# Attention softmax: row maxima turned by a transposing DMA instead of TensorE and VectorE

## The chip, the cores and the metric

One core of one Trainium2 chip runs the whole program in one launch. The metric is the device time of one execution in microseconds, the median over several executions. Before the change it is 1306.86 us (three runs, 1306.70 to 1306.88).

## What is computed

`x` is (4, 1024, 128): 4 batches, 1024 tokens, width 128. There are 16 heads of 64.

```
n    = layernorm(x)
q, k, v = n @ Wq, n @ Wkv                    # 16 heads of 64
dots = q k^T * 64**-0.5 + bias[head, bucket(j - i)]
out  = softmax(dots) v ; out @ Wo + bo
x    = x + layernorm(that)
x    = x + layernorm(real(ifft(fft(layernorm(x)) @ w)) + bias)
```

The softmax subtracts from each row of `dots` something close to the row's maximum. This case is about how that maximum gets from where it is computed to where it is subtracted.

## The kernel before, in words

A **unit** is one head of one batch; there are 64, two to an iteration (a pair of heads), 32 iterations. A unit has 8 tiles. For each unit the scores are made twice.

- **Pass 1** (`pe_pass1`, L844, turn '1'): scores with queries in the partitions, 128 queries by 1024 keys, in f16 from the high parts alone. VectorE adds the bias and takes the row's maximum in one custom instruction with a read of its accumulator behind it (`dve_rowmax`, L1085, turn 'R'), into one column of `mcol`. After 8 tiles `mcol` holds 128 x 8 maxima: query in the partition, tile in the column.
- **The turn of the maxima** (turn 'm'): pass 2 wants them along the free axis of one partition. TensorE transposes `mcol` (`pe_max`, L888) into the PSUM bank `aux`; VectorE makes `SHIFT - max` of it in f16 (`dve_max`, L1117, `mrow`, 8 x 128); SyncE's queue copies that into one row of the operand `q2` (`sp_mrow`, L819).
- **Pass 2** (`pe_pass2`, L862, turn '2'): scores again, now transposed (keys in the partitions) and in two f16 parts. The spare rows of `k2`/`q2` carry the far bias and, in row 0 or 64, one times `SHIFT - max`. VectorE adds the bias near the diagonal (`dve_near`, L1097, turn 'N'), ScalarE takes the exponential (`act_exp`, L963, 'E'), and splits it in f16 high (`act_high`, L980, 'H') and, on GpSimd, low parts (`pool_low`, L1041, 'L').
- **Values** (`pe_values`, L877 to L879, turn 'V'): P times V, with 3 matmuls for each of 8 key tiles.
- The projections of the next pair (q/k 'q', v 'v'), the output of the last one ('t', 'y') and the token jobs ('x', 'z') go through the one PSUM bank `aux`. Its users take turns in a fixed sequence, `AUX`, by the semaphores `aux_done` and `aux_free`; the turn 'm' is one of them.

**The order of the work** is written out by hand: a string for each engine (L50 to L59), one letter a turn, repeated every iteration of 16 tiles, with the index at which each letter starts in `..._FIRST`. `turns` walks it. Pass 1 runs 11 tiles ahead of pass 2. In `PE_ORDER` the turn 'm' stands twice: for the odd unit behind a 'V' and ahead of '11', for the even unit between two '2'. The engines meet in semaphores alone, and each engine works strictly in its order, SyncE's queue too (`SP_ORDER`, 'TTWQKmmOX': two tables of the bias, the near table, q, k with the far rows, two rows of maxima, results, tokens).

What the first pass 2 tile of unit `u` waits for on TensorE:

```python
if tile == 0:
    pe.wait_ge(mrow_in, 16 * (u + 1))
    pe.wait_ge(low_in[u // 2 % 2], 16 * 6 * (u // 4 + 1))
```

The front (`sp_first`, `pool_first`, `pe_first`, `act_first`, `dve_first`) loads the weights, norms the first batch and makes the first pair's operands. There SyncE's queue issues, ahead of the first row of maxima, the tokens of the other three batches, `wos`, `fb`, `bob` and four writes of `far_d`.

## Time and profile before

| | |
|---|---|
| median of 3 runs | 1306.86 us |
| the profiled execution's own time | 1305.8 us |
| its span, first to last instruction | 1304.0 us |
| TensorE busy | 1256.6 us, 96% |
| ScalarE busy | 1188.2 us, 91% |
| VectorE busy | 1142.8 us, 88% |
| GpSimd busy | 1143.5 us, 88% |
| mean granted TensorE clock | 0.991 |

The span is what the profile's rows cover; 1.8 us lie around it. Overlapped matmuls count once in TensorE's busy time, so it tells that the engine has work in flight, not how fast it gets through it; the distance from one matmul's start to the next tells that. Times in rows are from the span's start.

### The profile page before, as it was taken

What the parts mean: (1) busy time and instruction counts of PE and PEld (TensorE: products, weight loads), DVE (VectorE), ACT (ScalarE), POOL (GpSimd) and SP (SyncE); (2) the same over time, 40 slices, a digit from 0 to 9 for tenths busy, and PEclk for the clock granted to TensorE, in tenths of its full rate; (3) what the DMA queues carried; (4) which work ended last, traced back from release to release, by engine and by line L of the source; (5) the groups of instructions that cost most, each with busy time, mean ns of one, the idle gap of its engine ahead of it and who ended that gap; (6) DMA issues with size and microseconds to landing.
All of it is one profiled execution on the core that took longest, in us unless ns stands there. A gap on an engine that the chain in (4) does not pass through costs nothing.

```text
span 1304.0 us, 42360 instructions
## 1 busy us (share of the span) xinstructions
PE 1256.6 (96%) x17494; PEld 809.8 (62%) x17494; DVE 1142.8 (88%) x2935; ACT 1188.2 (91%) x1473; POOL 1143.5 (88%) x686
## 2 busy tenths in 40 slices
PE   4699999999999999999999999999999999999996
PEld 2255666666666666666666666666666666666665
DVE  6888999989889889888889898988998998988865
ACT  5699999999999999988999999999899999998895
POOL 8399999988888999898899899998899899988893
PEclk9899999999999999999999999999999999999999
DMA  6732223332223333213333322333222343321301
GB/s 182 203 94 62 59 70 95 94 95 67 64 60 95 110 95 88 64 49 84 95 95 90 93 72 62 95 94 94 66 70 54 95 127 95 87 71 46 81 18 34
DMA packets 69793, 109.65 MB, mean 84 GB/s; under 512 B 11008, under 2 KB 33536, under 8 KB 69600
## 3 DMA queue, kind: packets, MB, share of 16 engines
q1 hardware_dynamic: 68960, 106.08, 30.3%
q8 instruction: 138, 2.26, 0.7%
q10 hardware_dynamic: 640, 0.86, 0.3%
q14 instruction: 55, 0.45, 0.1%
HBM read 53.06 MB, written 3.24 MB: 43 GB/s over the span
## 4 chain that ended last, share of the span: by engine, by line
PE 79%; ACT 9%; issue 4%; DVE 3%; POOL 2%; SPq 2%; DMA 1%; DVEq 0%; ACTq 0%
PE st L862 19%; PE pre L862 10%; PE pv L877 9%; PE pv L879 8%; PE pv L878 8%; PE aux L902 6%; PE st L844 6%; PE aux L932 4%; ACT P L963 4%; PE pre L844 3%; ACT PP L980 3%; PE aux L923 2%; POOL PP L1041 2%; PE aux L913 1%; ACT ys L1014 1%
## 5 line engine op out<-in xcount | busy, mean ns | idle before, releaser
L1041 POOL TENSOR_TENSOR PP<-P,PP 128x1024 f16<-128x1024 f32 x504 | 1061.3, 2138 | 126.2 <-ACT PP L980 123.6
L980 ACT ACTIVATE PP<-P 128x1024 f16<-128x1024 f32 x504 | 516.7, 1054 | 1.0
L1085 DVE CUSTOM_DVE_ANT_0 st<-st,toep 128x1024 f32<-128x1024 f32 x342 | 421.6, 1246 | 9.1 <-issue 7.4
L877 PEld LDWEIGHTS pv<-V,PP 128*128 128x128 f16 x4032 | 372.0, 99 | 87.6 <-issue 61.6
L877 PE MATMUL pv<-V,PP 128*128 128x65 f16 x4032 | 411.0, 193 | 1.4 <-POOL PP L1041 1.3
L878 PE MATMUL pv<-V,PP 128*128 128x64 f16 x4032 | 409.8, 193 | 0.0
L879 PE MATMUL pv<-V,PP 128*128 128x65 f16 x4032 | 408.7, 195 | 0.0
L878 PEld LDWEIGHTS pv<-V,PP 128*128 128x128 f16 x4032 | 373.7, 97 | 24.6
L879 PEld LDWEIGHTS pv<-V,PP 128*128 128x128 f16 x4032 | 374.0, 97 | 0.0
L963 ACT ACTIVATE P<-st 128x1024 f32<-128x1024 f32 x336 | 341.6, 1025 | 26.5 <-DVE st L1097 22.6
L862 PE MATMUL st<-q,k 128*128 128x512 f16 x1364 | 341.5, 380 | 4.9 <-ACT P L963 3.2
L1085 DVE CUSTOM_DVE_ANT_0 pre<-pre,toep 128x1024 f32<-128x1024 f32 x170 | 212.0, 1247 | 5.1 <-issue 4.4
L862 PEld LDWEIGHTS st<-q,k 128*128 128x128 f16 x1364 | 122.0, 98 | 146.2 <-ACT P L963 13.1
L1097 DVE TENSOR_TENSOR st<-st,near 128x308 f32<-128x308 f32 (+1 forms) x341 | 160.2, 470 | 27.6 <-PE st L862 24.5
L963 ACT ACTIVATE P<-pre 128x1024 f32<-128x1024 f32 x168 | 172.2, 1025 | 12.4 <-DVE pre L1097 9.7
L862 PE MATMUL pre<-q,k 128*128 128x512 f16 x684 | 176.0, 380 | 2.8 <-ACT P L963 1.7
L844 PE MATMUL st<-k,q 64*128 64x512 f16 x684 | 123.7, 389 | 8.2 <-DVE mcol L1085 4.6
L1125 DVE SCALAR_TENSOR_TENSOR loT<-aux,hiT 128x512 f16<-128x512 f32 x124 | 85.4, 688 | 31.5 <-ACT hiT L987 27.9
L862 PEld LDWEIGHTS pre<-q,k 128*128 128x128 f16 x684 | 60.9, 98 | 74.0 <-ACT P L963 7.0
L1097 DVE TENSOR_TENSOR pre<-pre,near 128x308 f32<-128x308 f32 (+1 forms) x171 | 80.3, 470 | 15.0 <-PE pre L862 13.5
L987 ACT ACTIVATE hiT<-aux 128x512 f16<-128x512 f32 x124 | 73.7, 594 | 14.5 <-PE aux L902 11.6
L932 PEld LDWEIGHTS aux<-wos,OT 128*128 128x128 f32 x496 | 62.5, 191 | 15.0 <-ACT OT L1001 10.7
(188 smaller groups left out, 1379.7 us busy)
## 6 DMA issues: line engine op xcount, KB each, us to landing
toep<-brow_d SPq DMA_DIRECT2D x64, 480.0 KB, 4.6
q<-hiT SPq DMA_DIRECT2D x128, 128.0 KB, 2.4
k<-hiT SPq DMA_DIRECT2D x124, 128.0 KB, 2.3
near<-erow_d SPq DMA_DIRECT2D x64, 154.0 KB, 4.3
q<-loT SPq DMA_DIRECT2D x64, 128.0 KB, 2.4
k<-loT SPq DMA_DIRECT2D x64, 128.0 KB, 2.4
k<-far_d SPq DMA_DIRECT2D x62, 64.0 KB, 2.0
ys<-L_attn_x SPq DMA_DIRECT2D x7, 512.0 KB, 5.8
```

The costliest lines, as they stand in the source:

```text
L844: last = nc.tensor.matmul(dst[:, 512 * half:512 * half + 512], high[rows, u % 4, 128 * tile:128 * tile + 128], k1[rows, u % 4, 512 * half: ...
L862: last = nc.tensor.matmul(dst[:, 512 * half:512 * half + 512], kk[:, u % 4, 128 * tile:128 * tile + 128], qq[:, u % 4, 512 * half:512 * ha ...
L877: nc.tensor.matmul(acc, PP[:, u % 2, j, 0, part], v[:, DH:2 * DH + 1], start=(j == 0), stop=False)
L878: nc.tensor.matmul(acc[:, 0:DH], PP[:, u % 2, j, 0, part], v[:, 0:DH], start=False, stop=False)
L879: last = nc.tensor.matmul(acc, PP[:, u % 2, j, 1, part], v[:, DH:2 * DH + 1], start=False, stop=(j == NT - 1))
L932: last = nc.tensor.matmul(aux[:, 128 * g:128 * g + 128], OT[:, 128 * g:128 * g + 128], wos[:, s // 2 % PAIRS, :], start=True, stop=True)
L963: nc.scalar.activation(P32[:, a % RING, :], scores(('2', a))[:, :], ACT.Exp).then_inc(exp_done, 1)
L980: nc.scalar.activation(PP[:, u % 2, j, 0, :], P32[:, a % RING, :], ACT.Copy).then_inc(ph_done, 1)
L1041: nc.gpsimd.tensor_tensor(PP[:, u % 2, j, 1, :], P32[:, a % RING, :], PP[:, u % 2, j, 0, :], ALU.subtract).then_inc(lo_done, 1)
L1085: nc.vector.tensor_tensor_reduce(out=banks[:, :], in0=banks[:, :], in1=toep[:, u % 3, 128 * tile:128 * tile + N], scale=1.0, scalar=-3.0e3 ...
L1097: nc.vector.tensor_tensor(banks[:, lo:hi], banks[:, lo:hi], near[:, u % 4, lo - first:hi - first], ALU.add).then_inc(near_done, 1)
L1125: nc.vector.scalar_tensor_tensor(out=loT[:, which, part], in0=aux[:, :], scalar=(QSCALE, KSCALE)[which] / WSCALE, in1=hiT[:, which, part], ...
```

## The change

`mcol` becomes f16, 2 x 128 columns, set to zero once (the memset counts up `mcol_free`); 8 of the 128 columns of a half are written. The row-maximum instruction gives the negated maximum (scale -1, min). The turns 'm' of TensorE and VectorE are gone, and with them their two places in the `aux` sequence. SyncE's queue issues in place of the one copy a transposing DMA of 128 x 128 f16 from `mcol` to `mturn`, waits until it has landed, and then copies 8 of its rows into the row of `q2`. The constant `SHIFT` no longer goes with the maximum: `q2`'s spare rows are set to `SHIFT`, and the ones of `k2` are two rows in place of one. In the front, two of the four copies of k go from ScalarE's queue to SyncE's; the first turn of the maxima stands ahead of the `far_d` writes; `wos`, `fb`, `bob` and the last batch's tokens are loaded behind unit 1's maxima.

```diff
-PE_ORDER = '11Vq222qVV11q2V2xV12VV22Vm11Vv11VV222v12V11zVVt12y11Vt2y12m2qV'
+PE_ORDER = '11Vq222qVV11q2V2xV12VV22V11Vv11VV222v12V11zVVt12y11Vt2y122qV'
-DVE_ORDER = 'RNqRRNqNNqGRqNRNsNRGNxNmRRRRNvNGNRvNRzRRNyRRNyGmN'
+DVE_ORDER = 'RNqRRNqNNqGRqNRNsNRGNxNRRRRNvNGNRvNRzRRNyRRNyGN'
...
-        mcol = sb("mcol", [128, 2, NT], f32)
+        mcol = sb("mcol", [128, 2, 128], f16)
+        mturn = sb("mturn", [128, 2, 128], f16)
...
+        def sp_maxima(sp, u):
+            a = 0 if u % 2 == 0 else 64
+            sp.wait_ge(rowmax_done, NT * (u + 1))
+            wait(sp, mrow_in, 16 * (u - 1))
+            sp.dma_start_transpose(mturn[:, u % 2:u % 2 + 1, :], mcol[:, u % 2, :]).then_inc(mturn_in, 16)
+            sp.wait_ge(mturn_in, 16 * (u + 1))
+            sp.dma_start(q2[a:a + 1, u % 4, :], mturn[0:NT, u % 2, :]).then_inc(mrow_in, 16)
...
+            sp.wait_ge(high0_done, 2)
+            for dst, src in ((k1[A, 1], hiT[Bh, 1]), (k1[Bh, 1], hiT[Bh, 1])):
+                sp.dma_start(dst, src).then_inc(k_in, 16)
...
-            for b, landed in ((1, x1_in), (2, x2_in), (3, x3_in)):
+            for b, landed in ((1, x1_in), (2, x2_in)):
                 sp.dma_start(ys[:, of(b), :], xv[:, of(b), :]).then_inc(landed, 16)
-            sp.dma_start(wos[:, :, :], wo.rearrange("(a p) n -> p a n", p=128)).then_inc(wos_in, 16)
-            sp.dma_start(fb[:, :], fbias.rearrange("(a n) -> a n", a=1).to_broadcast([128, D])).then_inc(fb_in, 16)
-            sp.dma_start(bob[:, :], bo.rearrange("(a n) -> a n", a=1).to_broadcast([128, D])).then_inc(fb_in, 16)
+            sp_maxima(sp, 0)
...
+        def sp_later(sp):
+            sp.dma_start(wos[:, :, :], wo.rearrange("(a p) n -> p a n", p=128)).then_inc(wos_in, 16)
+            sp.dma_start(fb[:, :], fbias.rearrange("(a n) -> a n", a=1).to_broadcast([128, D])).then_inc(fb_in, 16)
+            sp.dma_start(bob[:, :], bo.rearrange("(a n) -> a n", a=1).to_broadcast([128, D])).then_inc(fb_in, 16)
+            sp.dma_start(ys[:, of(3), :], xv[:, of(3), :]).then_inc(x3_in, 16)
...
-                nc.gpsimd.memset(q2[a:a + 32, i, :], 0.0).then_inc(zeroed, 1)
+                nc.gpsimd.memset(q2[a:a + 32, i, :], SHIFT).then_inc(zeroed, 1)
...
-                nc.gpsimd.memset(k2[a:a + 1, i, :], 1.0).then_inc(zeroed, 1)
+                nc.gpsimd.memset(k2[a:a + 2, i, :], 1.0).then_inc(zeroed, 1)
...
-            for dst, src in ((k1[A, 0], hiT[A, 1]), (k1[Bh, 0], hiT[A, 1]), (k1[A, 1], hiT[Bh, 1]), (k1[Bh, 1], hiT[Bh, 1])):
+            for dst, src in ((k1[A, 0], hiT[A, 1]), (k1[Bh, 0], hiT[A, 1])):
                 act.dma_start(dst, src).then_inc(k_in, 16)
...
-            def pe_max(pe, u):
-                ...
-                nc.tensor.transpose(aux[0:NT, 0:128], mcol[:, u % 2, :], ident).then_inc(aux_done, 1)
...
+                    wait(dve, mturn_in, 16 * (u - 1))
+                    dve.wait_ge(mcol_free, 1)
...
-                                               scale=1.0, scalar=-3.0e38, op0=ALU.add, op1=ALU.max,
+                                               scale=-1.0, scalar=3.0e38, op0=ALU.add, op1=ALU.min,
...
-            def dve_max(dve, u):
-                dve.wait_ge(aux_done, AUX['m', u] + 1)
-                wait(dve, mrow_in, 16 * u)
-                nc.vector.tensor_scalar(mrow[:, :], aux[0:NT, 0:128], -1.0, SHIFT, ALU.mult, ALU.add).then_inc(aux_free, 1)
```

`sp_later` is called behind `sp_maxima(sp, 1)`. The sums over `wos`, `bob` and `fb` (`dve_sums_of`), which stood behind the turns 'm' 2 and 4 of VectorE, stand behind its row maxima 24 and 40.

**How the instructions move.** TensorE in the middle of the program, where an odd unit's turn 'm' stands between the last matmuls of a 'V' and two pass 1 tiles; before:

```order
L877 MATMUL pv<-V,PP 128x65
L878 MATMUL pv<-V,PP 128x64
L879 MATMUL pv<-V,PP 128x65
L888 MATMUL aux<-identity,mcol 8x128 [waits rowmax_done,aux_free]
L844 MATMUL st<-k,q 128x512 [waits exp_done,k_in,q_in]
L844 MATMUL st<-k,q 128x512
L844 MATMUL pre<-k,q 128x512 [waits exp_done]
```

and now (pass 1 is L854, the values L887 to L889):

```order
L887 MATMUL pv<-V,PP 128x65
L888 MATMUL pv<-V,PP 128x64
L889 MATMUL pv<-V,PP 128x65
L854 MATMUL st<-k,q 128x512 [waits exp_done,k_in,q_in]
L854 MATMUL st<-k,q 128x512
L854 MATMUL pre<-k,q 128x512 [waits exp_done]
```

The transpose is gone from between them and nothing takes its place.

SyncE's queue over one iteration, before:

```order
L796 DMA k<-hiT 64x1024 x3
L798 DMA k<-loT 64x1024 x2
L313 DMA k<-far_d 32x1024 x2
L819 DMA q<-mrow 1x8x128 [waits aux_free] x2
L771 DMA toep<-brow_d 128x1920 [waits rowmax_done] x2
L778 DMA near<-erow_d 128x308 [waits near_done]
```

and now:

```order
L812 DMA k<-hiT 64x1024 x3
L814 DMA k<-loT 64x1024 x2
L328 DMA k<-far_d 32x1024 x2
L272 DMA_TRANSPOSE mturn<-mcol 128x1x128 [waits mrow_in,rowmax_done]
L274 DMA q<-mturn 1x8x128 [waits mturn_in]
L272 DMA_TRANSPOSE mturn<-mcol 128x1x128 [waits mrow_in,rowmax_done]
L274 DMA q<-mturn 1x8x128 [waits mturn_in]
```

Each copy into the row of `q2` has become two DMAs with a wait of the queue on the first one's landing; the first no longer waits for VectorE's turn on `aux` but for the row maxima themselves.

VectorE in the front, behind the first ten row maxima, before:

```order
L1085 ISA st,mcol<-st,toep 128x1024
L1085 ISA mcol 128x1
L1117 TENSOR_SCALAR mrow<-aux 8x128 [waits aux_done]
L1083 MEMSET gate 128x1 [waits pre_done]
L1085 ISA st,mcol<-st,toep 128x1024
L1085 ISA mcol 128x1
L1125 SCALAR_TENSOR_TENSOR loT<-aux,hiT 128x512 [waits low_in0,hi_done]
```

and now:

```order
L1090 ISA st,mcol<-st,toep 128x1024
L1090 ISA mcol 128x1
L1088 MEMSET gate 128x1 [waits pre_done]
L1090 ISA st,mcol<-st,toep 128x1024
L1090 ISA mcol 128x1
L1125 SCALAR_TENSOR_TENSOR loT<-aux,hiT 128x512 [waits low_in0,hi_done]
```

The scaled copy of the turned maxima no longer stands between the row maxima.

## Rows read from the trace of the kernel before

**Rows 1.** One iteration: length, busy us of PE, PEld, DVE, ACT, POOL (x instructions)

```profile
678.00:716.20 38.20, 38.20 (x543) 24.72 (x542) 34.76 (x93) 36.59 (x46) 34.98 (x19) 1.00 0.29 78
```

**Rows 2.** Waits of TensorE from 110 to 1257 us: us, times, longest

```profile
PE st L862 <- ACT P L963: 2.4, 10, 0.4
PE pre L862 <- ACT P L963: 1.2, 5, 0.3
PE st L844 <- DVE mcol L1085: 0.4, 1, 0.4
```

**Rows 3.** Timeline of GpSimd behind the front

```profile
52.71 16.85 POOL L1041 TENSOR_TENSOR PP<-P,PP 128x1024 f16<-128x1024 f32 x8 [23.70 <-ACT PP L980]
...
102.68 8.50 POOL L1041 TENSOR_TENSOR PP<-P,PP 128x1024 f16<-128x1024 f32 x4
```

**Rows 4.** The chain that ended last, the front's part (start, us, what)

```profile
42.58 4.01 DMA q<-mrow
```

**Rows 5.** Timeline of TensorE (start, us): odd turn, same spot without it, even turn

```profile
602.45 0.20 PE L879 MATMUL pv<-V,PP 128*128 128x65 f16 x1
602.48 0.27 PE L888 MATMUL aux<-identity,mcol 128*8 128x128 f32 x1
602.68 0.39 PE L844 MATMUL st<-k,q 64*128 64x512 f16 x2
...
597.19 0.20 PE L879 MATMUL pv<-V,PP 128*128 128x65 f16 x1
597.32 0.39 PE L844 MATMUL st<-k,q 64*128 64x512 f16 x2
...
583.21 0.27 PE L888 MATMUL aux<-identity,mcol 128*8 128x128 f32 x1
583.32 1.03 PE L862 MATMUL pre<-q,k 128*128 128x512 f16 x4
```

**Rows 6.** The turn's instructions from 110 us on: ns min/median/max, first and last start

```profile
L888 PE MATMUL aux<-identity,mcol x60: 271/272/273, 118.9 to 1258.5; 128*8 128x128 f32 x60
L1117 DVE TENSOR_SCALAR mrow<-aux x59: 278/279/280, 119.2 to 1241.8; 8x128 f16<-8x128 f32 x59
```

**Rows 7.** Timeline: an odd unit's last maximum and first pass 2 tile, then an even one's

```profile
599.37 1.05 SPq L313 DMA_DIRECT2D k<-far_d  x2
600.30 0.14 DVE L1085 DVE_READ_ACCUMULATOR2_ANT mcol<- 128x1 f32 x1
606.77 0.59 PE L862 MATMUL pre<-q,k 128*128 128x512 f16 x2
...
577.73 0.14 DVE L1085 DVE_READ_ACCUMULATOR2_ANT mcol<- 128x1 f32 x1
587.58 0.59 PE L862 MATMUL pre<-q,k 128*128 128x512 f16 x2
```

**Rows 8.** DMA issues by line: KB each, median us from issue to landing

```profile
near<-erow_d SPq DMA_DIRECT2D x64, 154.0 KB, 4.3
k<-far_d SPq DMA_DIRECT2D x62, 64.0 KB, 2.0
far_d<-PP SPq DMA_DIRECT2D x4, 256.0 KB, 5.0
```

**Rows 9.** The front's timeline, ScalarE's queue, VectorE and SyncE's queue

```profile
22.19 2.64 ACTq L418 DMA_DIRECT2D k<-hiT  x4
38.51 0.14 DVE L1085 DVE_READ_ACCUMULATOR2_ANT mcol<- 128x1 f32 x1
40.87 0.27 DVE L1117 TENSOR_SCALAR mrow<-aux 8x128 f16<-8x128 f32 x1
42.23 0.13 DVE L1085 DVE_READ_ACCUMULATOR2_ANT mcol<- 128x1 f32 x1
47.78 0.39 DVE L1097 TENSOR_TENSOR st<-st,near 128x218 f32<-128x218 f32 x1 [1.36 <-PE st L862]
```

**Rows 10.** A wait of TensorE between 20 and 110 us: us, times, longest

```profile
PE aux L902 <- DVE mrow L1117: 1.6, 1, 1.6
```

More of the change, by code:

```diff
@@ L129, in turns @@
                 yield what, index
-AUX_TURNS = [turn for turn in turns(PE_ORDER, PE_FIRST) if turn[0] in 'qvtymxz']
+AUX_TURNS = [turn for turn in turns(PE_ORDER, PE_FIRST) if turn[0] in 'qvtyxz']
 AUX_TURNS += [(what, 2 * ITERS - 4 + half) for half in range(2) for what in 'ty']
@@ L315, in pool_first @@
         def pool_first(pool):
+            nc.gpsimd.memset(mcol[:, :, :], 0.0).then_inc(mcol_free, 1)
             nc.gpsimd.memset(lst[:, 0, 60:61], EPS).then_inc(eps_ready, 1)
@@ L814, in sp_result @@
                 sp.dma_start(outv[:, of(b), :], ys[:, of(b), :]).then_inc(result_out[b], 16)
-            def sp_mrow(sp, u):
-                a = 0 if u % 2 == 0 else 64
-                sp.wait_ge(aux_free, AUX['m', u] + 1)
-                sp.dma_start(q2[a:a + 1, u % 4, :], mrow[:, :]).then_inc(mrow_in, 16)
             def pe_scores_free(pe, turn):
@@ L881, in pe_values @@
                     last.then_inc(pv_done, 1)
-            def pe_max(pe, u):
-                wait(pe, aux_free, AUX['m', u])
-                if u == 0:
-                    pe.wait_ge(m_copied, 1)
-                pe.wait_ge(rowmax_done, NT * (u + 1))
-                nc.tensor.transpose(aux[0:NT, 0:128], mcol[:, u % 2, :], ident).then_inc(aux_done, 1)
             def pe_project_qk(pe, s):
@@ L1211, in _ @@
                         sp_result(sp, index)
-                    else:
-                        sp_mrow(sp, index)
+                    elif index > 0:
+                        sp_maxima(sp, index)
+                        if index == 1:
+                            sp_later(sp)
                 sp.wait_ge(aux_free, AUX['z', ENDED[2] + 5] + 1)
@@ L1228, in _ @@
                         pe_values(pe, index)
-                    elif what == 'm':
-                        pe_max(pe, index)
                     elif what == 'q':
@@ L1289, in _ @@
                         dve_values(dve, index)
-                    elif what == 'm':
-                        dve_max(dve, index)
-                        if index in (2, 4):
-                            dve_sums_of(dve, index // 2 - 1)
                     elif what == 'q':
```

9 lines of the change are left out of this document (5 added, 4 removed).

## The prediction

> **What bounds the kernel now.** I first read the busy time of one iteration in the middle of the program [rows 1]. The reader is to see that TensorE has work in flight in all of its 38.20 us, VectorE in 34.76, ScalarE in 36.59 and GpSimd in 34.98. So the others have 1.6 to 3.4 us to spare in each iteration. The waits of TensorE from 110 to 1257 us [rows 2] say the same more sharply: 4.0 us in 1147. There TensorE's own stream of instructions sets the time, and a microsecond taken from that stream is a microsecond gained. Before 110 us it is otherwise. GpSimd waits 23.7 us for its first tile, which comes at 52.71, and is then at work until 102.68 + 8.50 = 111.2 [rows 3]: here the end is set by when the first tile of probabilities comes, and that by when the first row of maxima has landed [rows 4].
>
> **The turn on TensorE.** Busy TensorE overstates an instruction, so I take starts. The transpose is shown with 272 ns [rows 6], but its place in the stream is smaller. In an odd unit the step from L879 over it to L844 is 602.68 - 602.45 = 0.23 us; the same step without it is 597.32 - 597.19 = 0.13 [rows 5]. In an even unit the next matmul starts 583.32 - 583.21 = 0.11 us after it, and nothing else is moved. Both say 0.11 us (0.10 to 0.11), and 60 of them lie behind 110 us [rows 6]: 60 x 0.11 = **6.6 us gained**.
>
> **The turn on VectorE and the `aux` bank.** 59 times 0.278 us leave VectorE there [rows 6], and no turn on `aux` is shared with it. VectorE has 3.4 us to spare in the iteration [rows 1] and TensorE waited 0.4 us for it [rows 2], so I put this at nothing; its upper bound is the 4.0 us of all TensorE's waits. The row maximum itself changes its scale, its comparison and the type of its result; I put that at nothing too. Should each cost more, 16 of them in an iteration are hidden until each costs 3.4 / 16 = 0.2 us more.
>
> **The new way of the maxima.** In an odd unit the last maximum is there at 600.30 + 0.14 = 600.44 and TensorE starts the unit's pass 2 at 606.77: 6.33 us; in an even unit 577.87 to 587.58, 9.71 us [rows 7]. The 30 odd units from 3 to 61 have the same distance within 0.02. With the transpose gone from between, 6.22 and 9.6 are left. In this time must go: the queue's wake-up (0.05, an estimate), the transposing DMA, another 0.05, and the copy of 2 KB. SyncE's queue is free in time: it issues the last far rows until 599.37 + 1.05 = 600.42 [rows 7]. No row shows a transposing DMA. The nearest are plain ones [rows 8]: the shortest with a landing moves 64 KB in 2.0 us, and 154 KB take 4.3. I take 2.0 for the transpose (32 KB), since it is nearest in size, and 2.0 for the copy, which is smaller still: 4.1 us, hidden in 6.22 with 2.1 to spare. At the upper end, 4.3, it is 6.4: 0.18 us late in each of 30 odd units, 5.4 us lost. Below 2.0 nothing is gained. Behind the queue's wait stand `toep` and `near` of later units; before, they stood behind the wait for VectorE's turn, which came after the same maximum, so little comes later. What is late next would be pass 2 of the odd unit, not the even one.
>
> At this place stands a rule against the change. The Trainium skill (VectorE: DVE Perf Modes, the three transpose paths, and its rules for authors) says to transpose 128 x 128 on TensorE where PSUM will do, with 390 ns there and 1309 ns by DMA. The trace agrees that TensorE's is cheap: 272 ns, of which the stream feels 0.11. By the page's 1309 ns on top of a whole plain DMA's 2.0, the chain would be an estimated 5.4 us, still inside 6.22, and the sum would be the same; by the rule alone the change would be a loss.
>
> **The front.** (a) ScalarE issued four copies of k in 2.64 us [rows 9]; now two, and SyncE's queue, idle then, two. k lands and ScalarE comes to its next work 1.3 us sooner, and VectorE's first maxima with it. (b) The first unit's last maximum is there at 38.65, but VectorE's turn comes at 40.87 behind two more maxima, SyncE's queue is busy with loads, `wos` and `far_d`, issues the row at 42.58, and it lands 4.01 us later, at 46.59, behind what is in flight [rows 4, 9]. Now: 38.65 - 1.3 + 4.1 = 41.5. (c) Then VectorE is the next to be late. The first near tile starts at 47.78 after 1.36 us of idling [rows 9]. So its work ahead of that ends at 47.78 - 1.36 = 46.42, and with 1.3 us and the turn's 0.27 gone at 44.85. A part of its waiting ahead goes too, since TensorE waited 1.6 us with the first q projection for VectorE's turn on `aux` [rows 10]; I count 0.55 of it (an estimate, a third), which makes 44.3. So near and with it GpSimd's first tile come 47.8 - 44.3 = **3.5 us** sooner, and what follows until 111 us is GpSimd's own work, unchanged: the 3.5 us stay. Bounds: nothing, if another operand turns out late; 46.6 - 41.5 = 5.1, if only the row's landing counts. The `far_d` writes now follow the row; they are wanted only by the second pair's far rows, behind that pair's k in the same queue. `wos` is wanted by VectorE some 15 us after its new place. The zeroing of `mcol` lies in GpSimd's 23.7 idle us.
>
> **Sum.** The profiled execution has 1305.8 us: 1305.8 - 6.6 - 3.5 = 1295.7. The median of the runs shown, 1306.86, is 1.06 above it: **1296.8 us**.
>
> **Rivals.**
> 1. *The transposing DMA is slow.* Nothing in the trace excludes it, since no row shows one. It decides from the point where it eats the gain: (6.6 + about 2 of the front) / 30 = 0.29 us late in each odd unit, which is a transposing DMA of 6.22 + 0.29 - 2.1 = 4.4 us. With 5.0, as `far_d` writes of 256 KB take [rows 8], the odd units are 0.88 late, 26 us: 1306.9 - 6.6 - 2 + 26 = 1324 us. The waits would be TensorE's, at the first pass 2 tile of odd units alone. Against it: 32 KB is a small transfer. The Trainium skill's rule above points to this side. Chance 0.18.
> 2. *It is late by little* (a transposing DMA of 4.1 to 4.3 us, the other end of the bounds): 1297 + 5.4 = 1302, and 1306 if the front gives nothing as well. Chance 0.08.
> 3. *TensorE's gain turns into waits for ScalarE.* ScalarE is busy 36.59 of 38.20 us, and TensorE's waits are nearly all for it [rows 1, 2]. If the freed 0.2 us an iteration went there, the front alone would be left: 1303.4. Against it: 1.6 us to spare. Chance 0.06.
> 4. *The change doesn't do what it says*: the row maximum gets another, longer form. From 0.2 us each VectorE bounds; at twice its length the time would be over 1500. Chance 0.02.
>
> **How the numbers follow.** The forecast has 0.66, with its own range from 1292 (the front's upper bound and VectorE's relief) to 1300.3 (nothing in the front). To hold 8 in 10 the range also takes in rivals 2 and 3: 1292 to 1306. About 0.2% (2.6 us) is what a measurement of this kernel can tell from no change, so faster means below 1304.3: 0.66 + 0.06 + 0.05 of rival 2 = 0.77; the same: 0.05; slower: rival 1, 0.16, and rival 4: 0.18.
>
> **What would show it.** Right: the step from L889 to L854 at the turn's old place is 0.13; iterations of 38.0 us in place of 38.2 or 38.4; TensorE's waits from 110 us on still about 4 us and none for a DMA; the transposing DMA landed within 4 us of its issue; GpSimd's first tile at about 49.2; VectorE's row maxima as long as before. Wrong: waits of TensorE's pass 2 for `mturn` or for the row of `q2`, 30 times; or iterations as long as before with waits for ScalarE; or a first tile of GpSimd that has not moved.

## The result, and the profile after

The changed kernel takes **1300.0 us** (median of 6 runs, 1299.56 to 1301.06) against 1306.87 us before (6 runs on the same chip, 1306.65 to 1307.39). The ratio is 0.9946, with a 95% interval from 0.9935 to 0.9957: 6.9 us less, where 10.1 had been predicted. The profiled execution took 1301.06 us, the slowest of its six, with a span of 1299.3 us; the profiled one of the kernel before took 1305.8, 1.1 us less than its median, so the two profiles differ by 4.7 us only.

**The steady state.** The same iteration as in [rows 1], found by its matmuls (length, busy us of PE, PEld, DVE, ACT, POOL):

```profile
672.91:710.92 38.01, 37.92 (x541) 24.68 (x540) 34.15 (x85) 36.29 (x45) 34.96 (x18) 1.00 0.32 83
```

It is 38.01 us long where it was 38.20: 0.19 less, and two turns at 0.11 would have been 0.22. The place of the odd turn, in the timeline of TensorE after:

```profile
599.52 0.20 PE L889 MATMUL pv<-V,PP 128*128 128x65 f16 x1
599.65 0.39 PE L854 MATMUL st<-k,q 64*128 64x512 f16 x2
```

The step from the last of these matmuls to the next tile of pass 1 is 0.13 us, where [rows 5] had 0.23 with the turn between. TensorE's waits from 110 to 1252 us, after:

```profile
PE st L872 <- ACT P L966: 3.0, 9, 0.5
PE pre L872 <- ACT P L966: 1.7, 5, 0.5
PE st L854 <- DVE mcol L1090: 0.2, 1, 0.2
```

No DMA stands here, so the new way of the maxima is hidden from TensorE in the steady state (behind 1252 us the last unit's pass 2 waits 0.2 us for its row, once). But TensorE's waits for ScalarE have grown from 3.6 us [rows 2] to 4.7.

**The transposing DMA**, all instructions on its tile, after (ns min/median/max, first and last start), and its landing:

```profile
L272 SPq DMA_TRANSPOSE mturn<-mcol x64: 1105/1120/2155, 37.0 to 1251.5; - x64
L274 SPq DMA_DIRECT2D q<-mturn x64: 629/704/771, 40.7 to 1253.8; - x64
...
DMA to landing us min/median/max: 2.3/2.3/4.2
```

VectorE has a new wait, too, since it may write `mcol` again only when that has been turned. VectorE's waits from 110 to 1257 us, after:

```profile
DVE gate L1088 <- DMA mturn<-mcol: 3.0, 4, 0.8
```

The prediction did not name it; it is VectorE's idle time, and no wait of TensorE's for VectorE grew with it.

In its last line the transposing DMA takes 2.3 us at best and 4.2 at worst, to the prediction's 2.0. An even and an odd unit, after; these answer to [rows 7]. VectorE's timeline, the last maxima:

```profile
574.91 0.14 DVE L1090 DVE_READ_ACCUMULATOR2_ANT mcol<- 128x1 f16 x1
...
597.38 0.14 DVE L1090 DVE_READ_ACCUMULATOR2_ANT mcol<- 128x1 f16 x1
```

SyncE's queue:

```profile
575.09 1.12 SPq L272 DMA_TRANSPOSE mturn<-mcol  x1
578.66 0.68 SPq L274 DMA_DIRECT2D q<-mturn  x1
...
597.55 1.12 SPq L272 DMA_TRANSPOSE mturn<-mcol  x1
599.86 0.71 SPq L274 DMA_DIRECT2D q<-mturn  x1
```

TensorE, the first tiles of pass 2:

```profile
584.65 0.59 PE L872 MATMUL pre<-q,k 128*128 128x512 f16 x2
...
603.75 0.81 PE L872 MATMUL pre<-q,k 128*128 128x512 f16 x3
```

From the end of the last maximum to pass 2 it is 603.75 - 597.52 = 6.23 us in the odd unit and 584.65 - 575.05 = 9.60 in the even one, as the prediction had it (6.22 and 9.6). The copy is issued 2.31 us after the transposing DMA in the odd one here, 3.57 in the even one.

**The front.** SyncE's queue after, which answers to [rows 4], and VectorE's first near tile, which answers to the last of [rows 9]:

```profile
37.03 1.20 SPq L272 DMA_TRANSPOSE mturn<-mcol  x1
40.68 0.77 SPq L274 DMA_DIRECT2D q<-mturn  x1
41.59 2.89 SPq L314 DMA_DIRECT2D far_d<-PP  x4
...
52.13 2.52 SPq L812 DMA_DIRECT2D k<-hiT  x4
```

```profile
44.52 0.39 DVE L1102 TENSOR_TENSOR st<-st,near 128x218 f32<-128x218 f32 x1 [1.00 <-PE st L872]
```

The first transposing DMA took not 2.3 but 40.68 - 37.03 = 3.65 us here (2.39 in the second profile of the same program, below). The first near tile came at 44.52 instead of 47.78, 3.26 us sooner (predicted 3.5). But GpSimd's timeline after tells that less of it arrived:

```profile
50.49 16.83 POOL L1044 TENSOR_TENSOR PP<-P,PP 128x1024 f16<-128x1024 f32 x8 [21.27 <-ACT PP L983]
69.12 2.13 POOL L1044 TENSOR_TENSOR PP<-P,PP 128x1024 f16<-128x1024 f32 x1 [1.80 <-ACT PP L983]
...
88.58 10.52 POOL L1044 TENSOR_TENSOR PP<-P,PP 128x1024 f16<-128x1024 f32 x5 [0.66 <-ACT PP L983]
...
101.92 8.49 POOL L1044 TENSOR_TENSOR PP<-P,PP 128x1024 f16<-128x1024 f32 x4
```

Its first tile comes 2.22 us sooner than in [rows 3], its last group in the front 0.76 us sooner, and in between it waits 1.80 + 0.66 us, where before it waited 0.66 + 0.31; the prediction had counted this time as GpSimd's own work, unchanged. Two causes stand in the waits of TensorE from 20 to 110 us, after (`L854` is pass 1, `L872` pass 2):

```profile
PE st L854 <- DMA k<-hiT: 1.3, 1, 1.3
...
PE st L872 <- DMA q<-mturn: 0.9, 1, 0.9
```

The k of the second pair is issued behind the row and behind `far_d`, at 52.13, and TensorE waits 1.3 us for it. Unit 1's row is 0.9 us late (0.6 in the second profile). A third cause is the clock. TensorE's granted clock is 0.5 (1.2 GHz) from 25.9 to 46.4 us, where before it was so from 27.8 to 44.9. The stretch from 26 to 47 us after (length, busy us of the engines, granted clock third from the end):

```profile
26.00:47.00 21.00, 14.52 (x44) 3.61 (x45) 18.06 (x44) 11.62 (x13) 3.21 (x2) 0.51 0.71 172
```

Of the first unit's pass 2, TensorE's timeline after has

```profile
42.52 1.89 PE L872 MATMUL st<-q,k 128*128 128x512 f16 x4
44.20 1.91 PE L872 MATMUL pre<-q,k 128*128 128x512 f16 x4
```

that is 1.68 / 4 = 0.42 us a matmul, where at full clock the step is 0.216. Pass 2 starts 4.1 us sooner than before (42.52; 46.63 before), and after three tiles 2.2 are left.

**Where the time comes from.** I took the starts of all 17430 matmuls that both programs have (the turn's left out), in order, and subtracted one list from the other. At 110 us the changed program leads by 0.76 us, at 1257 us by 5.03: 4.27 in the steady state. (At 20 us it led by 0.34 already, where the second profile of the same program is 0.23 behind: so much is scatter. Behind 1257 the lead falls to 4.28, since TensorE's granted clock is at 1.2 GHz from 1288.9 to 1292.3 and from 1295.7 us on, where before it was so from 1297.6 on.) In the steady state the step from values to pass 1 at the odd turn's place gains 29 x 0.109 = 3.17 us, the step inside pass 2 at the even turn's 30 x 0.106 = 3.19. That is 6.36 for the 59 turns of this window, where the prediction had 6.6 for 60. Of it 1.85 us are lost again in the 29 steps from a tile of pass 1 to the next of pass 2 that lie in the middle of each iteration: this step takes 0.319 us when nothing is late, 0.490 on average before and 0.553 now, and the wait there is for the exponential of an earlier tile (L966). About 0.2 go in small steps.

### The profile page after: what moved, and what is told of

It reads as the page before. It is cut to its first block, busy times and chain, and to the rows that moved or that the text cites. A ratio compares the mean times of both kernels' runs of the same rounds, so it can differ in the third digit from the quotient of the medians.

```text
span 1299.3 us, 42229 instructions
## 1 busy us (share of the span) xinstructions
PE 1252.2 (96%) x17430; PEld 809.7 (62%) x17430; DVE 1132.5 (87%) x2871; ACT 1184.5 (91%) x1473; POOL 1143.0 (88%) x687
## 3 DMA queue, kind: packets, MB, share of 16 engines
q8 instruction: 137, 2.24, 0.7%
## 4 chain that ended last, share of the span: by engine, by line
PE 67%; POOL 14%; ACT 8%; issue 5%; DVE 3%; SPq 1%; DMA 1%; DVEq 0%; ACTq 0%; POOLq 0%
PE st L872 16%; POOL PP L1044 13%; PE pre L872 8%; PE pv L887 8%; PE pv L889 7%; PE pv L888 7%; PE st L854 5%; PE aux L905 5%; PE aux L935 4%; ACT P L966 3%; ACT PP L983 3%; PE pre L854 3%; PE aux L926 2%; PE aux L916 1%; ACT ys L1017 1%
## 5 line engine op out<-in xcount | busy, mean ns | idle before, releaser
L1090 DVE CUSTOM_DVE_ANT_0 st<-st,toep 128x1024 f32<-128x1024 f32 x342 | 422.1, 1248 | 9.2 <-issue 7.5
L887 PEld LDWEIGHTS pv<-V,PP 128*128 128x128 f16 x4032 | 372.1, 99 | 85.2 <-issue 59.3
L887 PE MATMUL pv<-V,PP 128*128 128x65 f16 x4032 | 410.9, 193 | 1.3 <-POOL PP L1044 1.3
L889 PE MATMUL pv<-V,PP 128*128 128x65 f16 x4032 | 408.6, 195 | 0.0
L889 PEld LDWEIGHTS pv<-V,PP 128*128 128x128 f16 x4032 | 374.1, 97 | 0.0
L966 ACT ACTIVATE P<-st 128x1024 f32<-128x1024 f32 x336 | 340.8, 1023 | 25.1 <-DVE st L1102 20.5
L872 PE MATMUL st<-q,k 128*128 128x512 f16 x1364 | 341.6, 381 | 5.1 <-ACT P L966 4.0
L1090 DVE CUSTOM_DVE_ANT_0 pre<-pre,toep 128x1024 f32<-128x1024 f32 x170 | 212.2, 1248 | 5.0 <-issue 4.1
L872 PEld LDWEIGHTS st<-q,k 128*128 128x128 f16 x1364 | 122.0, 98 | 149.8 <-ACT P L966 14.7
L966 ACT ACTIVATE P<-pre 128x1024 f32<-128x1024 f32 x168 | 171.9, 1023 | 11.3 <-DVE pre L1102 8.4
L872 PE MATMUL pre<-q,k 128*128 128x512 f16 x684 | 176.9, 381 | 4.5 <-DVE mcol L1090 2.1
L854 PE MATMUL st<-k,q 64*128 64x512 f16 x684 | 123.6, 389 | 7.8 <-DVE mcol L1090 4.1
L872 PEld LDWEIGHTS pre<-q,k 128*128 128x128 f16 x684 | 61.0, 98 | 77.7 <-ACT P L966 8.2
L1090 DVE DVE_READ_ACCUMULATOR2_ANT mcol<- 128x1 f16 x512 | 73.2, 143 | 0.0
```

Of the source, the lines that this page charges most:

```text
L854: last = nc.tensor.matmul(dst[:, 512 * half:512 * half + 512], high[rows, u % 4, 128 * tile:128 * tile + 128], k1[rows, u % 4, 512 * half: ...
L872: last = nc.tensor.matmul(dst[:, 512 * half:512 * half + 512], kk[:, u % 4, 128 * tile:128 * tile + 128], qq[:, u % 4, 512 * half:512 * ha ...
L887: nc.tensor.matmul(acc, PP[:, u % 2, j, 0, part], v[:, DH:2 * DH + 1], start=(j == 0), stop=False)
L889: last = nc.tensor.matmul(acc, PP[:, u % 2, j, 1, part], v[:, DH:2 * DH + 1], start=False, stop=(j == NT - 1))
L966: nc.scalar.activation(P32[:, a % RING, :], scores(('2', a))[:, :], ACT.Exp).then_inc(exp_done, 1)
L1090: nc.vector.tensor_tensor_reduce(out=banks[:, :], in0=banks[:, :], in1=toep[:, u % 3, 128 * tile:128 * tile + N], scale=-1.0, scalar=3.0e3 ...
```

## The experiments

Each ratio is against the kernel before, timed beside it on the same chip: 1306.57 us (23 runs) for the first four below, 1306.19 (10) for the next four, 1307.02 (21) for the last four. To be told apart were: what the turn's leaving gives by itself and what it costs in DMA; whether a part of TensorE's gain turns into waits for ScalarE; what the front's order gives by itself; and then what takes the front's gain away again.

### The turn alone, with the front's old order

```diff
-            sp_maxima(sp, 0)
...
+            sp.dma_start(wos[:, :, :], wo.rearrange("(a p) n -> p a n", p=128)).then_inc(wos_in, 16)
...
-                    elif index > 0:
+                    else:
                         sp_maxima(sp, index)
```

The edit is made to the changed kernel: unit 0's maxima stand behind `x3`, `wos`, `fb`, `bob` and `far_d` again, as `sp_mrow` stood, and all four copies of k on ScalarE's queue.

> The new turn of the maxima alone, with the front as before (k's four copies from ScalarE, all loads and the far_d writes ahead of the first row). My theory: the turn's gain is TensorE's place, 61 x 0.109 = 6.6 us from 110 us on, of which ScalarE takes back about 2.3 (the trace of the change: the step from pass 1 to pass 2 grew 29 times, 1.85 us in all), so 4.3 us are left; the front gives nothing, since the first row is issued behind the far_d writes at about 42.5 us and has a transposing DMA (2.3 us) more to go: 1306.9 - 4.3 = 1302.6, and up to 2 us more where the front gets later. Rival: the gain comes from the front's new order; then this is 1306 to 1307.

Measured: 1307.62 us (1303.85 to 1308.32, 11 runs), ratio 1.0003 (0.9994 to 1.0011): no gain at all, a miss by 5 us. The steady state did as expected (a lead of 4.53 us is won from 110 to 1257 us). What failed is the front. SyncE's queue in this kernel, and then a wait of TensorE from 20 to 110 us (L866 is pass 2 here):

```profile
42.41 2.64 SPq L272 DMA_TRANSPOSE mturn<-mcol  x1
47.87 0.77 SPq L274 DMA_DIRECT2D q<-mturn  x1
```

```profile
PE st L866 <- DMA q<-mturn: 5.1, 1, 5.1
```

Behind `wos` and beside the writes of `far_d` the transposing DMA takes 5.46 us, and the row's copy is issued 5.3 us after the plain row of before (42.58). Pass 2 starts at 49.71, TensorE's clock stays at 1.2 GHz until 55.4, and 6 us are gone before 110. So the DMA chain is cheap in the steady state and dear beside the front's loads: in the old order it eats all that leaving TensorE gives.

### The front's order alone, with the turn on TensorE

```diff
+            sp.wait_ge(zeroed, 12)
+            sp_mrow(sp, 0)
             sp.wait_ge(far_pool, 5)
...
+                    elif index > 0:
                         sp_mrow(sp, index)
+                        if index == 1:
+                            sp_later(sp)
```

The edit is made to the kernel before: `x3`, `wos`, `fb` and `bob` go into `sp_later` behind the second unit's row, and two of the four copies of k to SyncE's queue.

> The new order of the front alone (k split over two queues, first row ahead of the far_d writes, wos, fb, bob and batch 3 behind unit 1's row), with the turn still on TensorE and VectorE. My theory: the first row lands 3 to 4 us sooner, but half of that is lost to TensorE's clock at 1.2 GHz and 1.3 us to k of the second pair landing late, so that 0.7 to 1 us are left at 110 us: 1306 (1305.5 to 1306.5). Rival, my prediction's term: 3.5 us stay, 1303.4.

Measured: 1304.27 us (1303.34 to 1305.48, 11 runs), ratio 0.9982 (0.9974 to 0.9991): 2.3 us less. The lead at 110 us is 2.74 us, of which 2.25 are left at 1257 us. The parts don't add: +1.05 and -2.3 make -1.25, and both together 6.5 to 6.9 less. The new order is worth 2.3 us with the plain row, and 1.05 + 6.5 = 7.6 with the transposing DMA.

### Two transposes on TensorE

```diff
+                nc.tensor.transpose(aux[0:NT, 128:256], mcol[:, u % 2, :], ident)
                 nc.tensor.transpose(aux[0:NT, 0:128], mcol[:, u % 2, :], ident)
```

(of the kernel before)

> The kernel before with TensorE's transpose of the maxima issued twice, the first into columns of aux that nobody reads. My theory: each costs its place in the stream, 0.109 us, and TensorE's stream sets the time: 64 x 0.109 = +7.0, 1313.9, with nothing given back, since a wait can only shrink. Rival: a transpose costs its duration of 0.27 us, +17 us, 1324. Second rival: the stream had room at that place, within 2 us of 1306.9.

Measured: 1312.56 us (1311.0 to 1313.75, 5 runs), ratio 1.0042 (1.0030 to 1.0054): 6.0 us more. By matmul starts, the second transpose costs 59 x 0.109 = 6.44 us, and 1.7 come back at the very steps from pass 1 to pass 2 that lost 1.85 in the changed kernel. Its waits of TensorE from 110 us on:

```profile
PE st L862 <- ACT P L964: 0.6, 2, 0.3
...
PE pre L862 <- ACT P L964: 0.3, 1, 0.3
```

So the waits for ScalarE are 0.9 us with two transposes, 3.6 with one, 4.7 with none. This is what tells the steady state's story: a transpose is 0.109 us of TensorE's stream, as the rows before said, but part of each one stands in time that TensorE would spend waiting for the exponential. What I had written for this run, that nothing is given back, was wrong.

### The transposing DMA twice in a row

```diff
             sp.dma_start_transpose(mturn[:, u % 2:u % 2 + 1, :], mcol[:, u % 2, :]).then_inc(mturn_in, 16)
-            sp.wait_ge(mturn_in, 16 * (u + 1))
+            sp.wait_ge(mturn_in, 16 * (2 * u + 1))
+            sp.dma_start_transpose(mturn[:, u % 2:u % 2 + 1, :], mcol[:, u % 2, :]).then_inc(mturn_in, 16)
+            sp.wait_ge(mturn_in, 32 * (u + 1))
```

> The changed kernel with the transposing DMA done twice in a row, the second issued when the first has landed. The trace of the change shows 2.3 us from its issue to its landing. My theory: in odd units 6.2 us are there for the chain, one transposing DMA and the copy take about 4.4 of them, and 2.35 more make it 0.5 us late in 30 units: 1300 + 16 = 1316, with waits of TensorE for the row of q at the odd units' first pass 2 tile and none at the even ones. Rival: the copy lands faster than I think, all is still hidden, 1300. Second rival: the wait of SyncE's queue holds up what is behind it, then the even units wait too or TensorE waits for toep and k: over 1325.

Measured: 1350.34 us (1340.58 to 1354.23, 6 runs), ratio 1.031 (1.0276 to 1.0344). TensorE's waits from 110 us on:

```profile
PE st L874 <- DMA q<-mturn: 23.9, 18, 2.6
PE pre L874 <- DMA q<-mturn: 16.8, 10, 3.3
```

40.7 us in 28 odd units, 1.45 each; none in an even unit. (The front loses another 5 us: at 110 us this kernel is 4.5 behind the one before, where the changed kernel leads.) From the last maximum to the start of pass 2 an odd unit now takes 6.5 to 9.7 us, and from the issue of the copy to that start 1.83 us pass at the least. With that, the single chain of the changed kernel is 2.3 + 1.83 = 4.1 us where nothing disturbs it, the prediction's 4.1, and 6.1 where the transpose takes 4.2. Against 6.23 that is 2.1 us to spare, or 0.14. I had expected 1316 since I took the undisturbed length. Rival 1 of the prediction has this form exactly: the odd units pay, all at the first tile of pass 2.

### The changed kernel again

> The changed kernel once more, unedited, as the measure for the others of this call, and to see how its front falls out in another execution. My theory: 0.53% below the kernel before (6.9 us), of which 4.3 us come from 110 us on and 2.6 from the front; where its profile shows a longer stretch of TensorE at 1.2 GHz behind the first pass 2 tile, as in the first one (until 46.4 us), the front gives 0.8 us only, where shorter (until 43), 2.5 or more. Rival: the front is the same in every execution and the scatter lies elsewhere.

Measured: 1299.67 us (1299.55 to 1300.29, 5 runs), ratio 0.9952 (0.9939 to 0.9964). Its profiled execution has a span of 1297.9 us, 1.4 less than the first one's, in the same program. The steady state gains 4.22 us against 4.27. The difference lies ahead of 110 us: the lead there is 1.87 us, not 0.76, with TensorE at 1.2 GHz from 28.6 to 45.7. SyncE's queue in this execution, and two waits of TensorE from 20 to 110 us:

```profile
37.41 1.22 SPq L272 DMA_TRANSPOSE mturn<-mcol  x1
39.80 0.77 SPq L274 DMA_DIRECT2D q<-mturn  x1
...
51.36 2.38 SPq L812 DMA_DIRECT2D k<-hiT  x4
```

```profile
PE st L872 <- DMA q<-mturn: 0.6, 1, 0.6
PE st L854 <- DMA k<-hiT: 0.4, 1, 0.4
```

The first transposing DMA takes 2.39 us, with the same transfers of the program ahead of it that were there when it took 3.65; what differs is a 16 KB packet of an instruction queue (last part). All that follows it in SyncE's queue is issued 0.8 to 0.9 us sooner, the second pair's k among it, and TensorE waits 0.9 us less for that k. Pass 2 itself does not start sooner (42.80): the row has landed at 41.59, but TensorE is still at a q projection that waited for VectorE. A sizing of the front from one profile is uncertain by a microsecond.

### `far_d` written from ScalarE's queue

```diff
-            for i in range(4):
-                sp.dma_start(far_d.ap().rearrange("h r j -> r h j")[:, 4 * i:4 * i + 4, :], far_parts[i]).then_inc(far_out, 16)
...
+            for i in range(4):
+                act.dma_start(far_d.ap().rearrange("h r j -> r h j")[:, 4 * i:4 * i + 4, :], far_parts[i]).then_inc(far_out, 16)
```

> The changed kernel with the four far_d writes issued from ScalarE's queue, behind its own far rows, in place of SyncE's behind the first row. My theory: they hold up the second pair's q and k in SyncE's queue by 2.9 us, and TensorE waits 1.3 us for k at about 58 us; without them k is in time and 1 to 1.3 us are gained: 1298.8. Rival: what TensorE waits for at that place is hidden by GpSimd's or VectorE's work anyway: 1300. Second rival: ScalarE's 2.7 us of issuing make it late for q, +1 us.

Measured: 1301.95 us (1299.88 to 1302.53, 6 runs), ratio 0.9963 (0.9951 to 0.9975), slower than the changed kernel. TensorE's wait for the second pair's k is gone as expected. But now the 1 MB of `far_d` moves beside the first transposing DMA. ScalarE's and SyncE's queue in this kernel:

```profile
35.17 3.61 ACTq L441 DMA_DIRECT2D far_d<-PP  x4
...
37.03 2.10 SPq L272 DMA_TRANSPOSE mturn<-mcol  x1
42.20 0.77 SPq L274 DMA_DIRECT2D q<-mturn  x1
```

5.17 us in place of 3.65 or 2.39. Pass 2 starts 1.5 us later than in the changed kernel's first profile and the clock stays low until 49.9; at 110 us this kernel is 0.72 us behind the one before the change. Together with the turn alone this says what slows the DMA: not its place in the queue, but the bulk of `far_d` moving beside it. A plain row does not like it either: it took 4.01 us behind `far_d` in the kernel before [rows 4], and by the updates of its semaphore 1.76 with the row ahead of `far_d` in the run of the front alone.

### TensorE kept busy in the front

```diff
+                if a < WARM:
...
+                    for _ in range(WARM_MM):
+                        nc.tensor.matmul(pv[:, 0:512], wh[:, 0:128], xh[:, 0:512], start=True, stop=True)
```

Two matmuls more (`WARM_MM`), whose result nobody reads, behind each of the first ten tiles of pass 1 (`WARM`).

> The changed kernel with two more matmuls of 512 columns behind each of the first ten pass 1 tiles, into the bank pv before its first use (nobody reads them), so that TensorE does not idle between these tiles while VectorE takes their maxima. My theory: the granted clock comes back to 2.4 GHz earlier than 46 us, the first three or so pass 2 tiles take 0.87 us each in place of 1.7, and 1 to 2 us are gained: 1298.5. Rival: the clock is not what bounds there, since VectorE's near tiles and ScalarE follow at their own pace: 1300. Second rival: the added matmuls delay pass 1 at 1.2 GHz, +1 us.

Measured: 1301.02 us (1300.49 to 1301.74, 5 runs), ratio 0.9961 (0.9949 to 0.9974). The granted clock in the front, this kernel's stretches from 26 and from 44 us (length, busy us, the clock third from the right):

```profile
26.00:44.00 18.00, 14.90 (x56) 3.69 (x57) 17.44 (x42) 11.12 (x12) 4.00 (x2) 0.83 0.72 181
44.00:47.00 3.00, 3.00 (x14) 1.17 (x12) 1.96 (x4) 2.03 (x3) 0.00 (x0) 0.87 1.03 224
```

and of the changed kernel's second run:

```profile
26.00:44.00 18.00, 10.51 (x35) 2.46 (x36) 17.59 (x43) 11.29 (x12) 4.18 (x2) 0.57 0.68 177
```

With TensorE busy 14.9 of 18 us instead of 10.5 the clock is at 2.4 GHz from 31.1 on, but falls once more from 41.4 to 44.8, over the start of pass 2. VectorE's first near tile comes 0.5 us sooner than in the changed kernel's second run (44.33 against 44.82), the 24th 0.3 us, and the median is 1.35 us higher. The gain isn't there; but since the low clock was still there where pass 2 starts, the run doesn't say what pass 2 at full clock would be worth. (Two other runs show it, see the end of this part.)

### Pass 2 behind more values

```diff
-PE_ORDER = '11Vq222qVV11q2V2xV12VV22V11Vv11VV222v12V11zVVt12y11Vt2y122qV'
+PE_ORDER = '11Vq222qVV11q2V2xV12VV22V11Vv11VV222v1V211zVVt12y11Vt2y122qV'
```

> The changed kernel with one pass 2 tile of each iteration (the fourth of the odd unit) moved behind the V tile that followed it on TensorE. My theory: this is the place where ScalarE takes back a part of the gain (the step from pass 1 to pass 2, 29 times longer by 0.06 us, 1.85 us in all); 0.75 us later the exponential that it waits for is done, and the 1.85 us come back, perhaps with the 0.7 us of waiting that was there before: 1297.7. Rival: ScalarE's own work sets the iteration, then the wait appears at the next pass 2 tile, 1300. Second rival: VectorE and GpSimd get this tile later and TensorE waits for them at the values, over 1301.

Measured: 1301.61 us (1299.88 to 1302.9, 5 runs), ratio 0.9966 (0.9954 to 0.9979). One tile of pass 2 per iteration, the one that waits for the exponential, changes places with a group of values. TensorE's waits from 110 us on:

```profile
PE pv L887 <- POOL PP L1044: 0.5, 3, 0.2
...
PE pre L854 <- ACT P L966: 0.2, 1, 0.2
PE st L854 <- ACT P L966: 0.2, 1, 0.2
```

The waits for ScalarE fall from 4.7 to 0.4 us, so they hang on this one place. Yet from near tile 40 to 496 only 0.96 us are gained, and 0.88 are lost ahead of it, where values now stand before GpSimd has them ready. So most of what the waits for ScalarE lost did not come back as time. By matmul starts the waiting has moved: 16 steps within groups of values are late, 3.6 us long together in place of 0.5, and each ends 57 or 58 ns after a low part of GpSimd's; 13 steps from an `aux` turn to pass 1 have grown by 2.4 us together, and each ends 55 to 57 ns after an exponential. That the median is 1.9 above the changed kernel's, while the profiled execution is level with it, stays open in the main; its two slowest executions (1302.7 and 1302.9 us) have a mean granted clock of 0.988 and 0.989, and all five of the changed kernel beside it 0.990 or 0.991.

### The loads ahead of the first row

```diff
+            sp.dma_start(wos[:, :, :], wo.rearrange("(a p) n -> p a n", p=128)).then_inc(wos_in, 16)
+            sp.dma_start(fb[:, :], fbias.rearrange("(a n) -> a n", a=1).to_broadcast([128, D])).then_inc(fb_in, 16)
+            sp.dma_start(bob[:, :], bo.rearrange("(a n) -> a n", a=1).to_broadcast([128, D])).then_inc(fb_in, 16)
             sp_maxima(sp, 0)
```

> The changed kernel with one part of the front's reordering undone: wos, fb, bob and batch 3's tokens are loaded ahead of the first row of maxima again (the far_d writes stay behind it, k stays split). My theory: the transposing DMA is issued late and behind 1.5 MB in flight, as with the old front, where it took 5.5 us to land and the first pass 2 tile came at 49.7 us; here the far_d writes are not in the way, so the row lands at about 46 to 47 and 4 of the front's us are lost: 1304 (1302.5 to 1305). Rival: only the far_d writes and k's split matter, 1300.

Measured: 1304.19 us (1303.44 to 1305.33, 11 runs), ratio 0.9979 (0.997 to 0.9988), as expected. The maxima are ready at 37.0, the DMA is issued when the queue has come through the loads (`x3` among them), and takes 3.9 us, little more than in the changed kernel's first profile:

```profile
39.33 1.22 SPq L272 DMA_TRANSPOSE mturn<-mcol  x1
43.22 0.77 SPq L274 DMA_DIRECT2D q<-mturn  x1
```

The row's copy is 2.5 us later than in the changed kernel's first profile, and the time about 4. Of the 7.6 us that the new order is worth with the transposing DMA, this step holds about 4; the move of `far_d` behind the row was not undone by itself.

### All copies of k on ScalarE's queue

```diff
-            sp.wait_ge(high0_done, 2)
-            for dst, src in ((k1[A, 1], hiT[Bh, 1]), (k1[Bh, 1], hiT[Bh, 1])):
-                sp.dma_start(dst, src).then_inc(k_in, 16)
...
-            for dst, src in ((k1[A, 0], hiT[A, 1]), (k1[Bh, 0], hiT[A, 1])):
+            for dst, src in ((k1[A, 0], hiT[A, 1]), (k1[Bh, 0], hiT[A, 1]), (k1[A, 1], hiT[Bh, 1]), (k1[Bh, 1], hiT[Bh, 1])):
                 act.dma_start(dst, src).then_inc(k_in, 16)
```

> The changed kernel with k's four first copies on ScalarE's queue again. My theory: the first maxima start 1.3 us later and everything in the front with them, of which TensorE's clock and the late k of the second pair hide a part: +0.5 to +1.3 us, 1300.8. Rival: what bounds behind 50 us does not follow the first maxima, 1299.8.

Measured: 1301.2 us (1300.44 to 1303.43, 5 runs), ratio 0.9958 (0.9945 to 0.9970), by its ratio 0.8 to 1.6 us more than the changed kernel (0.9946 and 0.9952), within the intervals of both. The first unit's maxima come at 38.29, 1.3 us later than in the changed kernel's first profile and 0.9 later than in its second; part (a) of the prediction had 1.3. What that is worth in time is about a microsecond and no clear number.

### The other tokens behind the row

```diff
-            for b, landed in ((1, x1_in), (2, x2_in)):
-                sp.dma_start(ys[:, of(b), :], xv[:, of(b), :]).then_inc(landed, 16)
             sp_maxima(sp, 0)
+            sp.dma_start(ys[:, of(1), :], xv[:, of(1), :]).then_inc(x1_in, 16)
```

(and the third load behind the second row)

> The changed kernel with batch 1's tokens loaded behind the first row and batch 2's behind unit 1's, so that the first transposing DMA meets an empty queue. My theory: it lands in 2.3 us in place of 3.65, pass 2 starts 1.3 us sooner, and some 0.5 to 1 us of it stay: 1299.2. Rival: VectorE's order bounds there (its maxima end at 43.5 us), and the load behind the row makes the second pair's k later: 1300 or +0.5.

Measured: 1301.89 us (1301.15 to 1302.88, 5 runs), ratio 0.9959 (0.9946 to 0.9971). With these loads gone from beside it the transposing DMA still takes 40.42 - 36.94 = 3.5 us, where I had expected 2.3, and the changed kernel's second profile has 2.39 with the loads there: they aren't what makes it long or short. The first near tile comes 1.1 us sooner than in the changed kernel's first profile (43.41), as TensorE's clock is at 2.4 GHz from 40.1 to 57.2 us, and the time is lost again to the second pair's k:

```profile
PE st L854 <- DMA k<-hiT: 4.2, 1, 4.2
```

### VectorE's copy of the row twice

```diff
+                nc.vector.tensor_scalar(mrow2[:, :], aux[0:NT, 0:128], -1.0, SHIFT, ALU.mult, ALU.add)
                 nc.vector.tensor_scalar(mrow[:, :], aux[0:NT, 0:128], -1.0, SHIFT, ALU.mult, ALU.add)
```

(of the kernel before)

> The kernel before with VectorE's scaled copy of the turned maxima made twice. My theory: 0.28 us twice in each iteration fit in VectorE's 3.4 spare us; TensorE's waits from 110 us on stay under 4.5 us and the time within 1 us of 1306.4. Rival: a part of the change's gain is VectorE's 0.28 us and its wait of 0.3 for the transpose, then this costs 2 us or more.

Measured: 1308.39 us (1306.54 to 1310.55, 11 runs), ratio 1.0012 (1.0003 to 1.0021). In the profile the steady state loses 1.05 us for 59 more copies of 0.28: the step from values to pass 1 that comes some 2 us behind each even unit's transpose grows from 0.127 to 0.161 us, by 0.20 in the first and in the last iteration, 1.35 us in thirty steps, and a part comes back elsewhere. So VectorE's share of the turn was worth little, as the prediction said; the price for nothing was right to about a microsecond.

**The front in all runs.** Read together, the profiles size two of the three causes. From the first near tile to GpSimd's first tile 4.93 us pass wherever TensorE is at 2.4 GHz all this while (the kernel before, the front alone, the other tokens behind the row); where pass 2 starts at 1.2 GHz it is longer, and the longer the low clock lasts. In the table (us) "sooner" is GpSimd's first tile against 52.71 [rows 3]; the kernels that do a thing twice or change TensorE's order are left out:

| run | low clock behind pass 2's start | near to GpSimd | sooner | wait for k | sooner less wait | lead at 110 us |
|---|---|---|---|---|---|---|
| changed, first profile | 3.9 | 5.97 | 2.22 | 1.3 | 0.9 | 0.76 |
| changed, second profile | 2.9 | 5.45 | 2.44 | 0.4 | 2.0 | 1.87 |
| the turn alone | 5.7 | 6.85 | -5.85 | none | -5.9 | -6.32 |
| the front's order alone | none | 4.93 | 3.30 | 0.8 | 2.5 | 2.74 |
| `far_d` from ScalarE | 5.9 | 6.93 | -0.26 | none | -0.3 | -0.72 |
| TensorE kept busy | 2.5 | 5.25 | 3.12 | 0.9 | 2.2 | 2.17 |
| the loads ahead | 2.7 | 5.35 | 0.33 | 2.3 | -2.0 | -2.26 |
| k from ScalarE | 3.5 | 5.77 | 1.21 | 0.2 | 1.0 | 0.77 |
| the tokens behind | none | 4.93 | 4.37 | 4.2 | 0.2 | -0.18 |

The last two columns agree within 0.5 us, so the lead at 110 us is the first tile's lead less the wait for the second pair's k, and the wait for unit 1's row adds nothing of its own. In the changed kernel the low clock over pass 2's first tiles costs 5.97 - 4.93 = 1.0 us of it in the first profile and 0.5 in the second.

## Why the prediction was right or wrong

- **The transpose's place in TensorE's stream**: right. 0.11 us by three rows, 0.106 to 0.109 measured, 6.36 us for 59 turns. The instruction's shown 272 ns would have made 16.
- **The steady term of 6.6 us**: mis-sized. The step that failed is "a microsecond taken from that stream is a microsecond gained", and rival 3's low price with it. 4.3 us (4.2 to 4.5 in the changed kernel's two profiles and the turn alone) arrived. Of the missing 2.3, 1.85 are waits for ScalarE's exponential at one place in the iteration, which 0.9, 3.6 and 4.7 us of waits with two, one and no transposes show. The mean of ScalarE's busy time left 1.6 us to spare, but the wait is decided at one tile. [Rows 2] had shown this very wait, ten times.
- **VectorE and the `aux` bank at nothing, the row maximum unchanged**: right. The maxima's instruction has a mean of 1248 ns against 1246. Twice the copy costs about 1 us in the steady state.
- **The new chain, 4.1 us against 6.22**: the undisturbed length was right (2.3 + 1.83), and the distances were right to 0.01 us. But "2.1 to spare" holds only for 5 of the 30 odd units from 3 to 61. In 20 of all 64 units the transposing DMA takes up to 4.2 us, in 14 odd ones its issue waits 0.4 to 1.3 us for far rows in SyncE's queue, and the copy, mostly 1.7 to 1.8 us by the updates of its semaphore, takes up to 3.0. From the row's landing by these updates to the start of pass 2 the smallest distances are 0.21, 0.26 and 0.29 us, and in the run of the turn alone 0.05, just in time. That nothing was lost is so by a hair; rival 2 priced this, and the range rightly held it. So the step was right in its outcome, in part by luck.
- **Rival 1**: did not come. The Trainium skill (VectorE: DVE Perf Modes, Rules for kernel authors) prefers TensorE for a transpose of this size. By price alone the trace agrees: 0.109 us of TensorE's stream against 2.3 to 4.2 us of DMA. The time goes the other way here, since the DMA's price is paid in waiting time that nobody needs, and the turn alone, without the front's order, shows how close it was: 1.0003.
- **The front, 3.5 us**: the first near tile was right (3.26), and the step that failed is "what follows until 111 us is GpSimd's own work, unchanged: the 3.5 us stay". GpSimd's first tile gained 2.2 to 2.4, and 0.8 were left at 110 us in the first profile, 1.9 in the second. The medians say 6.9 - 4.3 = 2.6. In the terms of the table above, the clock at 1.2 GHz over pass 2's first tiles took 1.0 us (0.5 in the second profile) and the k of the second pair, late behind the row and `far_d`, 1.3 (0.4). The prediction looked at `far_d` and named the second pair's far rows as its only user. It saw that this pair's k stands in the same queue ahead of them, and did not ask when that k is wanted. Both could be seen. No run took one away with the transposing DMA in place without bringing another; with the plain row the front alone had no low clock behind pass 2's start, 0.8 us of waiting for k, and a lead of 2.74.
- **The first transposing DMA at 2.0 us**: 3.65 in the first profile, 2.39 in the second. With 2.39 the row landed before TensorE was ready for pass 2; the rest of SyncE's queue, and the second pair's k in it, came 0.8 us sooner.
- **The sum**: 1296.8 predicted, 1300.0 measured. 6.6 + 3.5 = 10.1 against 4.3 + 2.6 = 6.9: 2.3 too much in the steady state and 0.9 in the front. (The range's lower end, 1292, is by its own terms 1296.8 - 1.6 - 4.0 = 1291.2.) The chance of 0.77 for faster by over 0.2% had the right case.

None of the tried versions is faster than the changed kernel.

## What to carry to other kernels

Taking work from the engine that bounds returns its place in the stream of starts, not its shown duration, and of that only what the wait next in line leaves: look whether the engine already waits for another at one spot, since the freed time goes there first. A long DMA chain in place of a short engine step costs nothing while it fits, but its spare must be taken at its worst unit and not at its median, and the same chain can cost all the gain at the start of the program, where bulk transfers run beside it. Look at more than one profile of the same program before a microsecond of its start is explained. Order the queue there so that small urgent transfers have no bulk beside them, then look at who is now late behind the bulk.
